# Gamma and beta of the last norm on VectorE instead of GpSimd, in a graph kernel on one core

**Profiler page.** The page is one execution under the profiler, slowest core; times in us unless marked ns, Lnnn a source line. Parts: engine busy times, 40 slices in busy tenths (PEclk is TensorE's granted clock), DMA queues, the critical chain, the costliest instruction groups (busy, mean ns, idle before and its releaser), DMA issues. The chain is left out here.

```text
span 1927.4 us, 21894 instructions
## 1 busy us (share of the span) xinstructions
PE 1766.4 (92%) x7373; PEld 833.8 (43%) x7373; DVE 1626.1 (84%) x2456; ACT 1361.8 (71%) x2005; POOL 192.0 (10%) x160
## 2 busy tenths in 40 slices
PE   4769999899999999999998999999999999989894
PEld 2333354443544354443554345443544335543342
DVE  3778898999888988999889998889989998899822
ACT  1777758876788758887688767887588776887421
POOL 0000020110200010110201102100201102011202
PEclk8657999989998999989999999989999899999997
DMA  5622442034422343124420343224430244210000
GB/s 146 176 71 79 93 126 99 24 112 96 122 88 85 92 111 110 45 90 97 133 99 29 111 95 121 79 80 99 115 110 34 93 95 132 98 35 28 17 22 22
DMA packets 71220, 169.03 MB, mean 88 GB/s; under 512 B 14321, under 2 KB 27058, under 8 KB 71090
## 3 DMA queue, kind: packets, MB, share of 16 engines
q1 hardware_dynamic: 66626, 150.83, 26.9%
q0 software_dynamic: 4480, 16.78, 2.5%
HBM read 99.89 MB, written 17.33 MB: 61 GB/s over the span
## 5 line engine op out<-in xcount | busy, mean ns | idle before, releaser
L1053 ACT ACTIVATE scores<-scores,negmax 128x1024 f32<-128x1024 f32 x512 | 585.8, 1145 | 190.1 <-DVE negmax L1347 188.1
L1347 DVE CUSTOM_DVE_ANT_0 scores<-SP,bias 128x1024 f32<-128x1024 f32 x512 | 614.1, 1221 | 92.4 <-PE SP L504 59.3
L1305 DVE TENSOR_TENSOR ground<-ground,edge 128x1024 f32<-128x1024 f32 x512 | 595.2, 1216 | 52.3 <-ACT ground L1031 52.0
L1031 ACT ACTIVATE ground<-SP 128x1024 f32<-128x1024 f32 x512 | 497.2, 1025 | 199.5 <-PE SP L605 194.7
L504 PE MATMUL SP<-kst,qst 96*128 96x512 f32 x1024 | 430.6, 519 | 63.7 <-DVE negmax L1347 47.2
L605 PE MATMUL SP<-qst,kst 97*128 97x512 f32 x1024 | 381.4, 480 | 6.5 <-DVE shift L1365 2.1
L504 PEld LDWEIGHTS SP<-kst,qst 96*128 96x128 f32 x1024 | 189.5, 203 | 242.0 <-DVE negmax L1347 130.9
L605 PEld LDWEIGHTS SP<-qst,kst 97*128 97x128 f32 x1024 | 177.2, 202 | 253.8 <-ACT ground L1031 203.8
L628 PE MATMUL GB<-ground,vals 128*32 128x512 f32 x2048 | 280.7, 621 | 3.0 <-DVE ground L1305 2.7
L1053 ACT ACTIVATION_READ_ACCUMULATOR scores<-scores,negmax 128x1 f32 x512 | 96.1, 188 | 0.0
L1599 POOL TENSOR_SCALAR small<-mv 128x4 f32<-128x4 f32 x16 | 9.7, 605 | 846.3 <-DVE mv L1231 846.3
(11 more groups left out here) (129 smaller groups left out, 1804.4 us busy)
## 6 DMA issues: line engine op xcount, KB each, us to landing
adj_n<-in_adj SPq DMA_DIRECT2D x64, 512.0 KB, 4.1
turned<-in_adjT SPq DMA_DIRECT2D x32, 512.0 KB, 4.3
kst<-adj_t SPq DMA_DIRECT2D x120, 128.0 KB, 2.4
qst<-scores SPq DMA_DIRECT2D x84, 128.0 KB, 2.4
xT<-in_xT SPq DMA_DIRECT2D x8, 1024.0 KB, 7.9
qst<-final SPq DMA_DIRECT2D x128, 64.0 KB, 2.0
adj_t<-in_adjT SPq DMA_DIRECT2D x16, 512.0 KB, 4.6
x1c<-in_adjT SPq DMA_DIRECT2D x16, 512.0 KB, 3.4
```

The costliest lines, as they stand in the source:

```text
L1031: act.activation(probs[q % PSLOTS][:, 2 * hp:2 * hp + 2, :], SP[p % 2][:, :].rearrange("p (h n) -> p h n", h=2), ACT.Exp).then_inc(s["prob ...
L1053: act.activation(scores[u % SLOTS][:, :], scores[u % SLOTS][:, :], ACT.Exp, scale=-1.0, bias=negmax[:, h, t:t + 1], accum_out=rowsum[:, h, ...
L1305: dve.tensor_tensor(tile, tile, bc(edge[:, t, j % NH * HALF:(j % NH + 1) * HALF], [P, 2, HALF]), ALU.min).then_inc(s["prob_masked"], 1)
L1347: dve.tensor_tensor_reduce(out=scores[u % SLOTS][:, :], in0=SP[ring(u) % 2][:, :], in1=bias[t % BIAS_SLOTS][:, :], scale=-1.0, scalar=-NEG ...
```

**Starting point.**

- time, median of 3 runs: 1929.34 us
- the profiled execution's own time: 1928.91 us
- span of its profile: 1927.4 us
- TensorE busy: 1766.4 us (92%)
- VectorE busy: 1626.1 us (84%)
- ScalarE busy: 1361.8 us (71%)
- GpSimd busy: 192.0 us (10%)
- VectorE norm into `final`, L1243, 36 blocks: median 535 ns each
- GpSimd multiply L1610, 9 times: median 2362 ns each
- GpSimd add L1612, 9 times: median 2705 ns each

**Task.**

```python
x = _L0_gnn_ref(x, adj, ...)        # softmax attention over neighbours, layernorm
# second layer, its end:
out = (1.0 - z) * n + z * hid
mu = jnp.mean(out, axis=-1, keepdims=True)
var = jnp.var(out, axis=-1, keepdims=True)
return (out - mu) / jnp.sqrt(var + LN_EPS) * gamma + beta
```

**Change tried.** VectorE's first operation per block now subtracts the mean and multiplies by gamma; a second one multiplies by the reciprocal deviation and adds beta. GpSimd only waits for the result and stores it. A product of one column at the program's end reads its ones through a broadcast.

```diff
                     for t in range(4):
-                        dve.tensor_scalar(final[:, t, :], GB[banks[t // 2]][:, t % 2 * D:(t % 2 + 1) * D], mv2[:, t, 0:1],
-                                          rstd2[:, t:t + 1], ALU.subtract, ALU.mult).then_inc(s["fin_normed"], 1)
+                        dve.scalar_tensor_tensor(final[:, t, :], GB[banks[t // 2]][:, t % 2 * D:(t % 2 + 1) * D], mv2[:, t, 0:1],
+                                                 row["g1"][:, :], ALU.subtract, ALU.mult).then_inc(s["fin_normed"], 1)
+                    for t in range(4):
+                        dve.wait_ge(s["fin_normed"], up("fin_normed", 4 * f + t + 1))
+                        last = dve.scalar_tensor_tensor(final[:, t, :], final[:, t, :], rstd2[:, t:t + 1],
+                                                        row["b1"][:, :], ALU.mult, ALU.add)
+                        if t == 2:
+                            last.then_inc(s["fin_scaled"], 1)
+                    last.then_inc(s["fin_made"], 1)
...
-                    if not (mh == 1 and before and f == 0):
-                        pool.wait_ge(s["fin_normed"], up("fin_normed", 4 * (f + 1)))
-                        pool.tensor_tensor(final[:, :, :], final[:, :, :], bc(row["g1"][:, :], [P, 4, D]), ALU.mult).then_inc(s["fin_scaled"], 1)
-                        pool.wait_ge(s["fin_scaled"], up("fin_scaled", f + 1))
-                        pool.tensor_tensor(final[:, :, :], final[:, :, :], bc(row["b1"][:, :], [P, 4, D]), ALU.add).then_inc(s["fin_made"], 1)
                     pool.wait_ge(s["fin_made"], up("fin_made", f + 1))
...
-                pe.matmul(SP[0][:, 0:2], ones[:, :], flags[:, :], start=True, stop=True).then_inc(flag_ps, 1)
+                pe.matmul(SP[0][:, 0:2], ones[:, 0:1].broadcast_to([P, P]), flags[:, :], start=True, stop=True).then_inc(flag_ps, 1)
```

**Outcome.** Change in run time: -0.27%.

The kernel after takes 1924.35 us (median of 9 runs, 1922.36 to 1926.75), the one before 1929.41 us beside it (9 runs, 1928.4 to 1930.7). The ratio is 0.9973, 95% interval 0.9963 to 0.9984: faster by 5.1 us. The profiled execution after took 1923.49 us, with a span of 1921.9 us against 1927.4 us.

A forecast was written before the change was run, and what follows sets the result against it. The prediction took a tightly coupled loop of three engines with VectorE nearly full, and at the end an exposed chain of norm, multiply, add and store. It summed 1929.34 - 3.4 + 0.5 = 1926.4 us, range 1924.4 to 1930.0.

The forecast's parts named there:

- The direction: Whole kernel: faster, a gain of 0.15%; faster by over 0.2% had chance 0.18, within 0.2% 0.72, slower 0.10.
- this term as 3.4 us: End of the last batch: VectorE ends at about 1911.8 instead of GpSimd's add at 1915.20, store 3.4 us earlier.
- 0.5 us of loss into the seven prepared batches: Seven prepared batches: 0 to 1 us lost together, say 0.5 us; nothing counted for the eighth.
- the 0.15 us that each batch pays net: Prepared batch, before the second score tile: VectorE pays 1.4 us, gets back 1.25 us; the net should mostly vanish.
- VectorE pays about 1.4 us per prepared half: Norm of each half: four added 128x256 operations on SBUF cost VectorE 1.4 us.
- the four reads of PSUM: Norm of each half: they take as long as the old ones, 1.9 us, since only an operand is swapped.
- the 1.4 us taken from the earlier norm: Added SBUF operations of each half: sized by the earlier norm's four 128x256 operations, which took 1.38 us.
- It gets 1.25 us back from GpSimd: Each prepared batch: without GpSimd's passes, the bias operation no longer takes 1.93 us instead of its median 0.686 us.
- The strongest rival of the forecast: Prepared batches: first tile's delay carries through, 9.8 us lost against 3.4 us won, 1935.7 us; slower had chance 0.10.

**Why the prediction was wrong.**

The forecast was 1926.4 us, between 1924.4 and 1930.0 us, most likely no difference beyond 0.2%. Measured were 1924.35 us, a gain of 0.26%, just outside; a gain over 0.2% had been given a chance of 0.18. The direction and the main mechanism held; the size was short.

*The main cause.* At the end of the last batch, norm, GpSimd's multiply, its add and the store followed each other with nothing beside them. The store's issue came 7.65 us after the norm's start, and comes 4.17 us after it now: 3.48 us. With the new form at that one place alone the kernel took 0.9982 of the time before (3.5 us less, interval 1.4 to 5.4). The forecast had this term as 3.4 us.

*The failing step: the sum put 0.5 us of loss into the seven prepared batches and left 0.36 us out at the end.* Ahead of the third score tile behind the norm VectorE had waited 0.46 us for TensorE. The forecast itself expected this wait to take up the 0.15 us that each batch pays net, and counted 0.5 us of loss all the same, from no row. Measured, the stretch from GpSimd's reciprocal deviation to VectorE's row-sum reciprocal takes 37.59 to 37.61 us in all seven batches of both kernels: no loss. From the last store's issue to the final flag the forecast took the old 5.61 us, and it was 5.25 us. With both terms right the sum is 1929.41 - 3.48 - 0.36 = 1925.6 us. That still stands 1.2 us above the median, and this last part is not shown to be the change's: with the new form in the eight first halves alone the ratio was 0.9994 (0.9984 to 1.0004), which bounds what they bring between 3.1 us won and 0.8 us lost.

*The range.* It was built from the terms alone and ended 2.0 us below the sum. That the median came out 0.05 us beyond it, and not just inside, is chance: the nine runs lie between 1922.36 and 1926.75 us. Runs of one kernel differ by more than the terms in dispute: the kernel before spread over 7.6 us in 35 runs. Within the kernel with the new form only at the end, the fastest run took 1921.43 us at a mean granted clock of 0.946 and the slowest 1930.7 us at 0.939. The profiles show such a difference being made: behind the seventh batch TensorE stayed at 1.2 GHz (granted clock 0.50) until past 1736 us before and until about 1733 us after, and the lead there grew from 0.37 to 1.86 us over a stretch that the change does not touch. A kernel that differs from the one before only in its very last product left 1.2 GHz as early as the kernel after, and took 180.79 us from the seventh row-sum reciprocal to the last norm, against 181.71 us before and 180.56 us after.

*VectorE pays about 1.4 us per prepared half: right in the sum, partly by luck.* The eight operations of the new norm occupied it 3.16 us, the four of the old one 1.82 us, so 1.34 us more. Two errors cancelled in part. The forecast took the four reads of PSUM to stay as long as they were, and they became shorter: a block takes a median of 476 ns instead of 535 ns. The four operations on SBUF kept VectorE 1.59 us (351.16 - 349.57) instead of the 1.4 us taken from the earlier norm.

*It gets 1.25 us back from GpSimd: right, and it decided the sign.* The bias operation that ran into GpSimd's multiply went from 1.93 to 0.69 us. With one GpSimd pass left in the seven prepared batches it was 1.93 us again in the first of them, each batch took 38.75 us between the two landmarks instead of 37.60 us, and the kernel took 1934.37 us, a ratio of 1.0022 (1.0013 to 1.0032) to the kernel before. The strongest rival of the forecast was that the 1.4 us are paid and nothing of use comes back, 9.8 us over seven batches. Without this return it would have come near: 7 x 1.15 = 8.1 us. The Trainium skill, page "SBUF — State Buffer", section "Who interferes with whom", says that VectorE and GpSimd share a pair of SBUF ports as an exclusive lock for a whole instruction, which VectorE's `tensor_scalar` can take. The traces agree to within 0.14 us: the bias operation is 0.69 us long alone, and it ended 0.55 us after GpSimd's pass did.

**What to carry to other kernels.**

Before moving work off a slow helper engine, look in the trace for a longest instance far above the median on the engine that receives it: the helper may already be charging that engine, and the charge comes back with the move. Here 1.24 of 1.34 us came back, and only at the open end of the program, where nothing ran beside the chain, was there a gain. Compare two profiles between landmarks on either side of the changed work before believing an absolute position in them, and let the range allow for how far runs of one kernel scatter.

**What the runs showed that I had not expected.**

- A `scalar_tensor_tensor` of 128x256 fp32 from PSUM, with one per-partition scalar and a row from SBUF, took a median of 476 ns. The `tensor_scalar` that it replaced, with two per-partition scalars, took 535 ns. From SBUF the same form took 477 ns. Why is open.
- The stretch from the last store's issue to the final flag was 5.25, 5.27 and 5.26 us in the three kernels with the new form in the first halves, and 5.61, 5.60 and 5.61 us in the three with the old one there, whatever the end or the broadcast was. The store's landing took a median of 3.4 us in the profiles before and after. The DMA view shows one thing that goes with it: in the three long cases a packet of the instruction queue q14 moves 4.5 to 5.0 us after the issue, between the store's landing and the flag; in the three short ones none does, and the next comes 7.2 to 8.4 us after the issue, behind the flag. That this fetch of instructions is what costs the 0.35 us is not shown, since no run moved it alone.
- GpSimd's add took a median of 2.71 us beside the bias operation and 2.34 us at the end, where it ran alone, so it seems to pay for the overlap as well.
- In the last batch's first half the add ran beside a `scalar_tensor_tensor` of 128x512, which took 1.40 us there (at 1886.15) and 0.69 us in the kernel after. Those 0.71 us brought nothing: TensorE's products ran on without a gap beside them, and the stretch is 24.61 us before and 24.60 us after.
